# Graph-network kernel: 24-word list steps without unpacking, and selection matrices made two steps ahead

## The chip, the cores and the metric

The kernel runs on one core of one Trainium2 chip. The metric is device time in microseconds (us), of which the median of several executions is quoted. The profile is of one execution of its own.

## What is computed

The reference takes 50,000 nodes of 64 features and 25,000 edges (`src` random, `dst` skewed towards small numbers, sorted), and runs two graph networks with residuals around them:

```python
h = jnp.maximum(_layernorm(x, axis=-1), 0.0)
x = x + _L0_gnn_ref(h, edge_attr_64, src, dst, ...)
    # msg = h[src] + edge_feats; mean over the edges of each dst; two matmuls with batchnorm and relu
h = jnp.maximum(_layernorm(x, axis=-1), 0.0)
x = x + _L1_gnn_ref(h, edge_index, ...)
    # for l in range(3):
    #     out1 = seg_mean((h @ lin1_w[l].T)[src], dst, n)
    #     out2 = seg_mean((h @ lin2_w[l].T)[dst], src, n)
    #     h = relu(h @ root_w[l].T + root_b[l] + out1 + out2)
    # cat([x, h1, h2, h3]) @ final_w.T + final_b
```

All of it is float32. The costly part is the segment mean: seven of them are made, one in the first network and two in each of the three layers of the second.

## The kernel before

**Segment means by matmul.** Nodes are split into `T` = 400 tiles, edges (sorted by their tile) into `C` = 196 chunks of 128. A walk over both lists gives `PAIRS` = 595 pairs (tile, chunk). For each pair TensorE multiplies the chunk's 128 message rows of 64 features with a 128x128 selection matrix and adds the product at the tile's place in a ring of four PSUM banks (`ring`, 8 tiles a bank). Eight pairs are a **step**, so a segment mean has 75 steps (`HOTS`). Per step there are these parts:

- `Pairs.match` (L719), on VectorE: one comparison that writes the step's eight selection matrices `oh` from `kept_match`. There are three such buffers, so the match of step m waits until the pairs of step m-3 are done.
- `Pairs.add` (L724 to L742), on TensorE: it loads the step's eight list words into registers (L731), waits for the messages (`arrived`, L732), for a free PSUM bank (`free`, L733) and for the match (`hot`, L734), and issues eight fp32 matmuls (L740), each seen in the profile as two weight loads and two matmuls. A list word holds place, chunk offset and counts packed together; before each matmul TensorE's sequencer masks and shifts it.
- `Pairs.empty` (L744), on ScalarE: when a bank's eight tiles are complete, eight scaled copies (L750) move it to SBUF as means, and a copy (L753) clears it.
- `Gather.fetch` (L765), on GpSimd: one indirect DMA per chunk fetches its 128 rows. Four chunks are a group, and `arrived` counts whole groups. In each layer the second mean's gathers follow directly on the first's and reuse the same buffers.

**The first network** (`first_edges`): 75 steps of adds, and between them, for 49 of the steps, the ranking of the edges by their other end, of which TensorE does `Rank.prefix` (L289, L293) and VectorE `Rank.one_hot` (L282) and `Rank.read` (L302); each read is waited for by the next prefix matmul.

**A layer** (`layer_steps`) has two passes of 75 steps. `LAG` is 25. In the order written out in the program:

- First pass, TensorE: the pairs of step n, and from step 25 on `root(n-25)` (L899, four matmuls of 256 columns). VectorE: `match(n)`, and from step 27 on `add_root(n-27)` (L955, L956, L958).
- Second pass, TensorE: the pairs of step n; from step 28 on `product(n-28)` (L928, four matmuls of 256 columns; in the last layer L922, of 128); from step 25 on `turn(n-25)` (L910, four transposes). VectorE: from step 29 on `keep_products(n-29)` (L978, two copies out of PSUM; in the last layer `add_product`, L985, one addition), then `match(n)`, then `add_means(n-25)` (L963), then `keep_turned(n-27)` (L971).

The second pass on VectorE reads:

```python
for n in range(HOTS + 4):
    if LAG + 4 <= n:
        add_product(n - LAG - 4) if last else keep_products(n - LAG - 4)
    if n < HOTS:
        pr.match(dve, 1, n)
```

SyncE's queue loads and stores the tables of the layer (in the first pass 256 KB each of `t_tab`, `y_tab`, `z_tab` per step). Four names serve for the stretches of a layer below: the **early** steps (before step 25 to 28, nothing but pairs) and the **late** steps of each pass. `sorted_tables` makes the lists on VectorE, once for each direction.

## Time and profile before

| | us |
|---|---|
| median of 3 runs | 4586.64 (4581.75 to 4587.11) |
| the profiled execution's own time | 4573.96 |
| its span, first to last instruction | 4571.9 |
| TensorE matmul busy | 3634.6 (79%) |
| VectorE busy | 2447.9 (54%) |
| GpSimd busy | 1998.3 (44%) |
| ScalarE busy | 1173.3 (26%) |
| mean granted TensorE clock | 0.685 |

The busy shares are averages over stages with different limits, so they are to be read stretch by stretch. The edge part lies from 690 to 1176 us of the span, the layers from 1980 to 2868, 2868 to 3750 and 3750 to 4560 us. A busy TensorE in this profile is one with matmuls under way, whatever its clock; the granted clock is told beside it, as a share of 2.4 GHz.

### The profile page before, as it was taken

What the parts mean: (1) busy time and instruction counts of PE and PEld (TensorE: products, weight loads), DVE (VectorE), ACT (ScalarE), POOL (GpSimd) and SP (SyncE); (2) the same over time, 40 slices, a digit from 0 to 9 for tenths busy, and PEclk for the clock granted to TensorE, in tenths of its full rate; (3) what the DMA queues carried; (4) which work ended last, traced back from release to release, by engine and by line L of the source; (5) the groups of instructions that cost most, each with busy time, mean ns of one, the idle gap of its engine ahead of it and who ended that gap; (6) DMA issues with size and microseconds to landing.
All of it is one profiled execution on the core that took longest, in us unless ns stands there. A gap on an engine that the chain in (4) does not pass through costs nothing. (4 is left out here: it accounts for less than half of the span.)

```text
span 4571.9 us, 67253 instructions
## 1 busy us (share of the span) xinstructions
PE 3634.6 (79%) x14649; PEld 2703.8 (59%) x14649; DVE 2447.9 (54%) x5069; ACT 1173.3 (26%) x3754; POOL 1998.3 (44%) x1771
## 2 busy tenths in 40 slices
PE   6632328888898978769998888899987879998877
PEld 1100005555444336558887666788866668888777
DVE  9946965555333678635743434267334333763333
ACT  0001202222222446623332111233311113333221
POOL 0004748882000037757777000777760017777400
PEclk9865555555555988858966666599566675985655
DMA  0003432221443569815824332277243332862432
GB/s 18 19 19 96 140 119 40 43 47 31 127 144 93 139 158 318 285 44 176 263 85 121 114 120 104 62 232 252 53 132 111 120 119 57 266 208 63 117 102 81
DMA packets 318020, 553.18 MB, mean 121 GB/s; under 512 B 89101, under 2 KB 89419, under 8 KB 317627
## 3 DMA queue, kind: packets, MB, share of 16 engines
q1 hardware_dynamic: 228155, 471.47, 31.4%
q0 software_dynamic: 78400, 52.30, 6.6%
q10 hardware_dynamic: 11200, 25.91, 2.1%
q8 instruction: 162, 2.65, 0.2%
q14 instruction: 103, 0.84, 0.1%
HBM read 267.89 MB, written 281.55 MB: 120 GB/s over the span
## 5 line engine op out<-in xcount | busy, mean ns | idle before, releaser
L765 POOL DMA_INDIRECT layer_msg<-m_tab,kept_other x1176 | 1267.1, 1077 | 1086.0 <-POOLq L92 727.0
L740 PE MATMUL layer_ps_ring<-layer_msg,layer_oh 128*128 x7140 | 1465.3, 366 | 322.7 <-DVE layer_oh L719 250.4
L740 PEld LDWEIGHTS layer_ps_ring<-layer_msg,layer_oh 128*128 128x128 f32 x7140 | 1341.1, 267 | 483.2 <-issue 405.7
L750 ACT ACTIVATE layer_mean<-layer_ps_ring,kept_inv 128x64 f32<-128x64 f32 x2400 | 523.4, 329 | 1921.8 <-PE layer_ps_ring L740 1914.4
L719 DVE TENSOR_TENSOR layer_oh<-kept_lanes,kept_match 128x1024 f32<-128x1024 f32 x450 | 547.6, 1219 | 445.6 <-PE layer_ps_ring L740 445.6
L336 POOL DMA_INDIRECT sorted<-early_pay,early_spot x196 | 207.7, 1060 | 670.3 <-POOLq L92 610.9
L978 DVE COPY layer_m<-layer_ps_w 128x512 f32<-128x512 f32 x200 | 138.1, 691 | 509.8 <-PE layer_ps_w L928 509.3
L336 POOL DMA_INDIRECT sorted<-attr_attr,early_spot x196 | 193.5, 987 | 430.3 <-POOLq L92 370.9
L765 POOL DMA_INDIRECT msg_own<-h_tab,early_other x196 | 318.7, 1626 | 104.4 <-issue 59.1
L928 PE MATMUL layer_ps_w<-kept_wt,layer_rows_t 128*128 128x256 f32 x800 | 346.8, 610 | 0.3 <-DVE layer_m L978 0.2
L740 PE MATMUL edges_ps_ring<-msg_own,edges_oh 128*128 x1190 | 266.2, 405 | 69.8 <-issue 44.6
L740 PEld LDWEIGHTS edges_ps_ring<-msg_own,edges_oh 128*128 128x128 f32 x1190 | 247.3, 307 | 97.8 <-issue 92.9
L928 PEld LDWEIGHTS layer_ps_w<-kept_wt,layer_rows_t 128*128 128x128 f32 x800 | 245.6, 322 | 52.6 <-issue 1.6
L302 DVE SCALAR_TENSOR_TENSOR edges_junk<-early_iota,early_tile,edges_ps_rank 128x400 f32<-128x400 f32 x196 | 123.2, 630 | 191.8 <-PE edges_ps_rank L289 189.2
L750 ACT ACTIVATE edges_mean<-edges_ps_ring,kept_inv 128x64 f32<-128x64 f32 x400 | 87.2, 329 | 450.2 <-PE edges_ps_ring L740 450.2
L216 PE MATMUL ln_ps_count<-ln_oh_tile,ln_oh_lane 128*128 128x400 f16 x196 | 85.7, 515 | 143.4 <-DVE ln_oh_tile L211 143.4
L1226 PE MATMUL mix_ps_z<-mix_turn_sb,early_w 64*128 64x500 f32 x200 | 184.9, 1078 | 0.0
L753 ACT COPY layer_ps_ring<-layer_zeros 128x512 f32<-128x512 f32 x300 | 176.9, 590 | 9.5
L985 DVE TENSOR_TENSOR layer_m<-layer_ps_w,layer_y 128x512 f32<-128x512 f32 x50 | 34.6, 691 | 226.8 <-PE layer_ps_w L922 226.8
L899 PE MATMUL layer_ps_w<-kept_wt,layer_turned_in 128*128 128x256 f32 x600 | 149.9, 394 | 0.0
L899 PE MATMUL layer_ps_t<-kept_wt,layer_turned_in 128*128 128x256 f32 x600 | 146.0, 386 | 0.0
L216 PEld LDWEIGHTS ln_ps_count<-ln_oh_tile,ln_oh_lane 128*128 128x128 f16 x196 | 20.4, 104 | 208.4 <-DVE ln_oh_tile L211 204.6
(243 smaller groups left out, 4397.6 us busy)
## 6 DMA issues: line engine op xcount, KB each, us to landing
layer_y<-y_tab SPq DMA_DIRECT2D x200, 256.0 KB, 3.9
m_tab<-layer_m SPq DMA_DIRECT2D x100, 512.0 KB, 3.9
layer_turned_in<-t_tab SPq DMA_DIRECT2D x150, 256.0 KB, 3.9
y_tab<-layer_y SPq DMA_DIRECT2D x150, 256.0 KB, 2.8
z_tab<-layer_mean SPq DMA_DIRECT2D x150, 256.0 KB, 3.3
layer_z<-z_tab SPq DMA_DIRECT2D x150, 256.0 KB, 3.0
m_tab<-fin_m SPq DMA_DIRECT2D x50, 512.0 KB, 4.3
t_tab<-layer_rows_t SPq DMA_DIRECT2D x100, 256.0 KB, 3.0
```

What stands on the lines that cost most here:

```text
L216: self.nc.tensor.matmul(self.ps[i % 2][:, 0:T], self.oh_lane[:, i, :], self.oh_tile[:, i, :], start=not past(g, 1) and i < 2, stop=isinsta ...
L302: self.nc.vector.scalar_tensor_tensor(out=self.junk[:, i, :], in0=self.so.iota[:, 0:T], scalar=self.so.tile[:, self.d, c], in1=self.ps[i % ...
L336: self.nc.gpsimd.indirect_dma_start(out=self.so.tables[self.d], out_offset=bass.IndirectOffsetOnAxis(ap=self.so.spot[:, c:c + 1], axis=0), ...
L719: self.nc.vector.tensor_tensor(self.oh[:, at % 3], self.k.lanes[:, :].unsqueeze(1).to_broadcast([P, 8, P]), self.k.match[:, d, 8 * n:8 * n ...
L740: add = self.nc.tensor.matmul(self.ring[:, bass.ds(place, D)], self.oh[:, hot % 3, q, :], msg[:, bass.ds(chunk, D)], start=False, stop=Tru ...
L750: last = self.nc.scalar.activation(to[:, j * D:(j + 1) * D], self.ring[:, bank + j * D:bank + (j + 1) * D], ACT.Copy, scale=self.k.inv[:, ...
L753: self.nc.scalar.copy(self.ring[:, bank:bank + 512], self.zeros[:, :]).then_inc(self.free, 1)
L765: self.nc.gpsimd.indirect_dma_start(out=to(q), out_offset=None, in_=table, in_offset=bass.IndirectOffsetOnAxis(ap=index(q), axis=0), **({" ...
L899: at = nc.tensor.matmul(two[g % 2][:, q * 4 * D:(q + 1) * 4 * D], turned_in[:, g % AHEAD, q * P:(q + 1) * P], k.root(layer), start=True, s ...
L928: at = nc.tensor.matmul(ps_w[:, q * 4 * D:(q + 1) * 4 * D], rows_t[:, g % 3, q * P:(q + 1) * P], k.lin(layer + 1), start=True, stop=True)
L978: nc.vector.tensor_copy(m[:, g % 3, h * 512:(h + 1) * 512], ps_w[:, h * 512:(h + 1) * 512]).then_inc(m_kept, 1)
L1226: nc.tensor.matmul(ps_z[h][:, 0:H * Q], k.w1[:, :], tn.sb[:, s % 2, h * H * Q:(h + 1) * H * Q], start=True, stop=True).then_inc(made, 1)
```

## The change

Three things are changed.

1. **List.** A step's entry has 24 words in place of 8: eight places, eight chunk offsets, and the two counts to wait for, ready to use. `Pairs.add` loads 18 of them and only adds base addresses. The list is made by copies in place of shifts and ors.
2. **Matches.** In each layer `match` runs two steps ahead of its step and stands first in VectorE's step; matches 0 and 1 are made before the loop, and those of the second pass at the end of the first. In the edge part it runs one step ahead.
3. **Ranks.** In the edge part `one_hot(r+1)` comes before `read(r)`, and `read(r)` in the step of its prefix instead of one step later.

```diff
@@ -37,6 +37,7 @@
 BATCHES = (PAIRS + 3) // 4
 HOTS = (PAIRS + 7) // 8
 STEP = 8
+WORDS = 24
 STEPS = (PAIRS + STEP - 1) // STEP
 WIDE = STEPS * STEP
 LAG = (C + J - 1) // 8
@@ -440,7 +441,6 @@
         ring_i = s.sb("ring_i", [1, W], I32)
         chunk_i = s.sb("chunk_i", [1, W], I32)
         fours_i = s.sb("fours_i", [1, W], I32)
-        starts_i = s.sb("starts_i", [1, W], I32)
         last_i = s.sb("last_i", [1, G], I32)
         ps_m = [s.ps(f"m{h}", [P, 512]) for h in range(2)]
         ps_x = [s.ps(f"x{h}", [P, 512]) for h in range(2)]
@@ -499,13 +499,15 @@
                 nc.vector.tensor_scalar(tile_i[:, :], tile_i[:, :], 3, None, ALU.logical_shift_right)
                 ch.link(nc.vector.tensor_scalar(ring_i[:, :], ring_i[:, :], 8 * BANKS - 1, 6, ALU.bitwise_and, ALU.logical_shift_left))
                 by_step = lambda x: x.rearrange("p (b q) -> p b q", q=STEP)
-                nc.vector.tensor_tensor(by_step(ring_i[:, :])[:, :, STEP - 2], by_step(ring_i[:, :])[:, :, STEP - 2], by_step(tile_i[:, :])[:, :, STEP - 1], ALU.bitwise_or)
+                ch.link(nc.vector.tensor_scalar(tile_i[:, :], tile_i[:, :], 1 + d * G, None, ALU.add))
                 ch.link(nc.vector.tensor_scalar(fours_i[:, :], chunk_i[:, :], 2, None, ALU.logical_shift_right))
-                ch.link(nc.vector.tensor_tensor(by_step(ring_i[:, :])[:, :, STEP - 1], by_step(ring_i[:, :])[:, :, STEP - 1], by_step(fours_i[:, :])[:, :, STEP - 1], ALU.bitwise_or))
+                ch.link(nc.vector.tensor_scalar(fours_i[:, :], fours_i[:, :], 1 + d * CG, None, ALU.add))
                 for to, width in ((k.list[:, d], D), (so.first_list, W_ROW))[0:2 - d]:
-                    ch.link(nc.vector.tensor_scalar(starts_i[:, :], chunk_i[:, :], width, None, ALU.mult))
-                    ch.link(nc.vector.tensor_scalar(starts_i[:, :], starts_i[:, :], 11, None, ALU.logical_shift_left))
-                    ch.link(nc.vector.tensor_tensor(to[:, :], starts_i[:, :], ring_i[:, :], ALU.bitwise_or))
+                    by_words = to[:, :].rearrange("p (b w) -> p b w", w=WORDS)
+                    nc.vector.tensor_copy(by_words[:, :, 0:STEP], by_step(ring_i[:, :]))
+                    nc.vector.tensor_scalar(by_words[:, :, STEP:2 * STEP], by_step(chunk_i[:, :]), width, None, ALU.mult)
+                    nc.vector.tensor_copy(by_words[:, :, 2 * STEP], by_step(fours_i[:, :])[:, :, STEP - 1])
+                    ch.link(nc.vector.tensor_copy(by_words[:, :, 2 * STEP + 1], by_step(tile_i[:, :])[:, :, STEP - 1]))
 
                 dve.wait_ge(fetched, 16)
                 at = D if d == 0 else 0
@@ -728,15 +730,14 @@
         if n % (STEP // 8) == 0:
             i = n // (STEP // 8)
             why = "places and chunks are clamped where the list is made"
-            _, self.at = self.nc.values_load_multi_w_load_instructions(list_of[0:1, STEP * i:STEP * (i + 1)], engines=[t.engine], min_val=0, max_val=(1 << 25) - 1, skip_runtime_bounds_check_because=why)
-            t.wait_ge(self.arrived, (self.at[STEP - 1] & 63) + (1 + d * CG))
-            t.wait_ge(self.free, (self.at[STEP - 2] & 63) + (1 + d * G))
+            _, self.at = self.nc.values_load_multi_w_load_instructions(list_of[0:1, WORDS * i:WORDS * i + 2 * STEP + 2], engines=[t.engine], min_val=0, max_val=msg.shape[1], skip_runtime_bounds_check_because=why)
+            t.wait_ge(self.arrived, self.at[2 * STEP] & 127)
+            t.wait_ge(self.free, self.at[2 * STEP + 1] & 127)
         t.wait_ge(self.hot, hot + 1)
         for q in range(8):
             if 8 * n + q < PAIRS:
-                packed = self.at[8 * n % STEP + q]
-                place = self.within(packed & ((8 * BANKS - 1) * D), (8 * BANKS - 1) * D)
-                chunk = self.within(packed >> 11, msg.shape[1] - msg.shape[1] // C)
+                place = self.within(self.at[8 * n % STEP + q], (8 * BANKS - 1) * D)
+                chunk = self.within(self.at[STEP + 8 * n % STEP + q], msg.shape[1] - msg.shape[1] // C)
                 add = self.nc.tensor.matmul(self.ring[:, bass.ds(place, D)], self.oh[:, hot % 3, q, :], msg[:, bass.ds(chunk, D)], start=False, stop=True, skip_group_check=True)
                 if q % 4 == 3 or 8 * n + q == PAIRS - 1:
                     add.then_inc(self.done, 1)
@@ -806,17 +807,16 @@
             def _(dve):
                 pr.zero(dve)
                 rk.second_start(dve)
+                pr.match(dve, 0, 0)
+                rk.one_hot(dve, 0, 0)
                 for n in range(HOTS):
+                    if n + 1 < HOTS:
+                        pr.match(dve, 0, n + 1)
                     for r in range(CG):
                         if ranks_at[r] == n:
-                            rk.one_hot(dve, r, r % 4)
-                    pr.match(dve, 0, n)
-                    for r in range(CG):
-                        if ranks_at[r] == n - 1:
+                            if r + 1 < CG:
+                                rk.one_hot(dve, r + 1, (r + 1) % 4)
                             rk.read(dve, r, r % 4)
-                for r in range(CG):
-                    if ranks_at[r] == HOTS - 1:
-                        rk.read(dve, r, r % 4)
                 rk.spots(dve)
 
             @block.scalar
@@ -985,16 +985,18 @@
                     nc.vector.tensor_tensor(m[:, g % 4, :], ps_w[:, g % 2 * 512:g % 2 * 512 + 512], y[:, (G + g) % AHEAD, :], ALU.add).then_inc(m_kept, 1)
 
                 pr.zero(dve)
+                pr.match(dve, 0, 0)
+                pr.match(dve, 0, 1)
                 for n in range(HOTS + 2):
                     if n < HOTS:
-                        pr.match(dve, 0, n)
+                        pr.match(dve, (n + 2) // HOTS, (n + 2) % HOTS)
                     if n >= LAG + 2:
                         add_root(n - LAG - 2)
                 for n in range(HOTS + 4):
+                    if n + 2 < HOTS:
+                        pr.match(dve, 1, n + 2)
                     if LAG + 4 <= n:
                         add_product(n - LAG - 4) if last else keep_products(n - LAG - 4)
-                    if n < HOTS:
-                        pr.match(dve, 1, n)
                     if LAG <= n < HOTS:
                         add_means(n - LAG)
                     if LAG + 2 <= n < HOTS + 2:
@@ -1564,7 +1566,7 @@
         self.inv = s.sb("inv", [P, 2, T])
         self.other = s.sb("other", [P, 2, C], I32)
         self.match = s.sb("match", [P, 2, WIDE])
-        self.list = s.sb("list", [1, 2, WIDE], I32)
+        self.list = s.sb("list", [1, 2, STEPS * WORDS], I32)
         self.full = s.sb("full", [1, 2, G], I32)
 
         self.wt = s.sb("wt", [P, LAYERS * 4 * D + 2 * D + 2 * LAYERS * 2 * D])
@@ -1613,7 +1615,7 @@
 
             with Scope(nc, "msg") as m:
                 own = m.sb("own", [P, C, W_ROW])
-                so.first_list = m.sb("first_list", [1, WIDE], I32)
+                so.first_list = m.sb("first_list", [1, STEPS * WORDS], I32)
                 sorted_tables(nc, k, so, 0, own)
                 first_edges(nc, k, so, h_tab, own, mean_tab)
             mix_nodes(nc, k, h_tab, mean_tab, z_t)
```

TensorE's instructions of a step of a layer's first pass (ISA and REGISTER_ALU are register instructions of its sequencer). Before, the load, the two waits and the first pairs:

```order
L731 TENSOR_LOAD kept_list
L732 REGISTER_ALU x2
L733 REGISTER_ALU x2
L740 ISA
L740 REGISTER_ALU
L740 ISA
L740 MATMUL layer_ps_ring<-layer_msg,layer_oh 128x64
```

The same place now:

```order
L733 TENSOR_LOAD kept_list
L734 REGISTER_ALU
L735 REGISTER_ALU
L741 ISA
L741 MATMUL layer_ps_ring<-layer_msg,layer_oh 128x64
L741 ISA
L741 MATMUL layer_ps_ring<-layer_msg,layer_oh 128x64
```

There is one register instruction ahead of a matmul where there were three, and two ahead of the step's waits where there were four.

VectorE's instructions where the second pass of a layer comes to its late steps (`layer_oh` is the match, `layer_m` the products kept, `layer_rows_t` the turned rows kept). Before:

```order
L971 TENSOR_SCALAR layer_rows_t<-layer_ps_t 128x512
L719 TENSOR_TENSOR layer_oh<-kept_lanes,kept_match 128x1024
L963 TENSOR_TENSOR layer_mean<-layer_mean,layer_z 128x512
L971 TENSOR_SCALAR layer_rows_t<-layer_ps_t 128x512
L978 COPY layer_m<-layer_ps_w 128x512 x2
L719 TENSOR_TENSOR layer_oh<-kept_lanes,kept_match 128x1024
L963 TENSOR_TENSOR layer_mean<-layer_mean,layer_z 128x512
```

Now:

```order
L971 TENSOR_SCALAR layer_rows_t<-layer_ps_t 128x512
L721 TENSOR_TENSOR layer_oh<-kept_lanes,kept_match 128x1024
L963 TENSOR_TENSOR layer_mean<-layer_mean,layer_z 128x512
L971 TENSOR_SCALAR layer_rows_t<-layer_ps_t 128x512
L721 TENSOR_TENSOR layer_oh<-kept_lanes,kept_match 128x1024
L978 COPY layer_m<-layer_ps_w 128x512 x2
L963 TENSOR_TENSOR layer_mean<-layer_mean,layer_z 128x512
```

The match stands ahead of the copies and is that of a step two later.

## Rows read from the trace of the kernel before

**Rows 1.** Windows: stretch, length; busy (count) PE, PEld, DVE, ACT, POOL; clock, DMA share, GB/s

```profile
690.00:1176.00 486.00, 409.15 (x1575) 278.04 (x1573) 259.62 (x658) 114.36 (x441) 310.66 (x192) 0.56 0.23 40
2008.50:2088.90 80.40, 73.43 (x321) 69.77 (x320) 24.51 (x20) 31.04 (x119) 62.12 (x61) 0.50 0.13 26
2117.20:2292.30 175.10, 174.61 (x963) 150.41 (x963) 130.05 (x241) 64.67 (x250) 138.53 (x121) 1.00 0.82 264
2317.70:2402.20 84.50, 77.17 (x336) 73.34 (x336) 25.73 (x21) 32.68 (x126) 65.30 (x64) 0.50 0.15 33
2461.80:2827.20 365.40, 296.36 (x1120) 246.21 (x1120) 148.69 (x201) 63.01 (x243) 46.75 (x45) 0.68 0.35 118
...
4227.20:4539.60 312.40, 246.70 (x1121) 227.32 (x1120) 121.02 (x161) 63.02 (x243) 48.19 (x49) 0.59 0.36 103
```

**Rows 2.** Windows, L719 (the matches) alone: how many steps each stretch holds

```profile
2117.20:2292.30 175.10, 48.69 (x40) 1.00 0.82 264
...
2461.80:2827.20 365.40, 48.66 (x40) 0.68 0.35 118
...
4227.20:4539.60 312.40, 48.63 (x40) 0.59 0.36 103
```

**Rows 3.** Waits, late steps of a second pass: us in total, times, longest

```profile
DVE layer_m L978 <- PE layer_ps_w L928: 217.2, 81, 4.9
...
PE layer_ps_ring L740 <- DVE layer_oh L719: 68.6, 40, 1.9
```

**Rows 4.** Timeline of one late step of a second pass: start us, us, engine, what

```profile
2503.92 3.73 PE L928 MATMUL layer_ps_w<-kept_wt,layer_rows_t 128*128 128x256 f32 x8
...
2506.05 0.69 DVE L978 COPY layer_m<-layer_ps_w 128x512 f32<-128x512 f32 x1 [4.70 <-PE layer_ps_w L928]
...
2507.44 1.06 PE L910 MATMUL layer_ps_t<-kept_ident,layer_mean 128*128 128x128 f32 x4
...
2507.68 0.69 DVE L978 COPY layer_m<-layer_ps_w 128x512 f32<-128x512 f32 x1 [0.95 <-PE layer_ps_w L928]
2508.29 1.22 DVE L719 TENSOR_TENSOR layer_oh<-kept_lanes,kept_match 128x1024 f32<-128x1024 f32 x1
...
2509.43 0.68 DVE L963 TENSOR_TENSOR layer_mean<-layer_mean,layer_z 128x512 f32<-128x512 f32 x1
...
2510.02 1.12 PE L740 MATMUL layer_ps_ring<-layer_msg,layer_oh 128*128 x6 [1.52 <-DVE layer_oh L719]
```

**Rows 5.** Timeline, early and late steps of a first pass, weight loads

```profile
2045.08 3.49 PEld L740 LDWEIGHTS layer_ps_ring<-layer_msg,layer_oh 128*128 128x128 f32 x16 [0.47 <-issue]
...
2161.17 1.60 PEld L899 LDWEIGHTS layer_ps_t<-kept_wt,layer_turned_in 128*128 128x128 f32 x8
2162.99 2.84 PEld L740 LDWEIGHTS layer_ps_ring<-layer_msg,layer_oh 128*128 128x128 f32 x16 [0.22 <-issue]
```

**Rows 6.** Sequencer's register instructions of L740: ns min/median/max

```profile
L740 PEldq FUSED_REGOPS  x16: 42/58/73, 2366.0 to 2368.8; - x16
...
L740 PEldq ALU_OP  x8: 32/32/36, 2366.1 to 2368.7; - x8
```

**Rows 7.** Loads of list words (L731): ns min/median/max; in the layers, then late second pass

```profile
L731 PEldq TENSOR_LOAD <-kept_list x450: 587/594/1485, 1980.0 to 4551.8; - x150
...
L731 PEldq TENSOR_LOAD <-kept_list x40: 592/1177/1485, 2466.5 to 2823.3; - x40
```

**Rows 8.** Timeline, two gathers of a late first-pass step

```profile
2160.09 0.94 POOL L765 DMA_INDIRECT layer_msg<-m_tab,kept_other  x1 [0.30 <-issue]
...
2165.56 1.74 POOL L765 DMA_INDIRECT layer_msg<-m_tab,kept_other  x1 [0.30 <-issue]
```

**Rows 9.** Timeline of the edge part: last ranking matmul, then the adds of its step

```profile
869.68 0.48 PE L293 MATMUL edges_ps_rank<-edges_rank_oh,early_upto 128*128 128x400 f16 x1
...
871.23 3.00 PEld L740 LDWEIGHTS edges_ps_ring<-msg_own,edges_oh 128*128 128x128 f32 x16 [1.45 <-issue]
```

**Rows 10.** Timeline, last instruction that makes a list in sorted_tables

```profile
1966.58 0.77 DVE L508 TENSOR_TENSOR kept_list<-tables_starts_i,tables_ring_i 1x600 int32<-1x600 int32 x1
```

## The prediction

> **What bounds the kernel now.** I read the stretches first, then the waits of the longest, then one step of it on the timeline, then the sequencer. The chain of waits that ended last spreads over too many lines to help; the reader should cut the run by stage.
>
> The windows [rows 1] divided by the matches in them [rows 2] give the time of a step. Early steps take 80.4/20 = 4.02 us in a first pass and 84.5/21 = 4.02 in a second, at a granted clock of 0.50. Late steps of a first pass take 175.1/40 = 4.38 us at clock 1.00, TensorE busy throughout. Late steps of a second pass take 365.4/40 = 9.14 us at 0.68 (the second layer runs the same program), in the last layer 312.4/40 = 7.81 at 0.59. The edge part takes 486 us for 75 steps at 0.56.
>
> *Late second pass.* TensorE waited for the match 40 times in 40 steps, 68.6 us [rows 3], and VectorE for TensorE's product, 217.2 us: a ring. One step shows it [rows 4]: product ends, second copy at 2507.68, only then the match at 2508.29, then pairs at 2510.02, behind 1.52 us of idle matmul time. The product's eight matmuls took 3.73 us, the rate of the half clock (1.2 GHz).
>
> *Sequencer.* At half clock the 16 weight loads of a step's pairs take 3.49 us, 0.218 each; at full clock they take 2.84, or 0.178 [rows 5], though the array then needs only half of 0.218. A pair thus costs 0.355 us at full clock: its three register instructions and the issue [rows 6], about 0.1 us each. At half clock these hide behind 0.436 of array, but there the list's load (0.594 us, [rows 7]) and seven register instructions ahead of the first matmul are not hidden: 4.02 - 3.45 = 0.57 us a step.
>
> *GpSimd.* A gather takes 0.94 + 0.30 = 1.24 us, some 1.7 [rows 8]. The early stretch holds 61 in 20 steps, the late one 121 in 40 [rows 1], so 3.05 and 3.03 a step; what is left of the step, 0.24 and 0.63 us, is stall that comes once a step. A step needs 196/75 = 2.61 chunks. GpSimd could thus serve a step of 2.61 x 1.24 + 0.24 = 3.5 us early and 3.9 us late. That is the next bound.
>
> **The change, part by part.** All sums are against the profiled execution, 4573.96 us; the median of the runs is 4586.64, so I add 12.7 at the end.
>
> *No unpacking.* Per pair two of three register instructions go, per step two of the four ahead of the waits. The remaining one does more (four additions); I take 0.2 us a pair, from the 73 ns of the longest [rows 6] plus spacing. Its bounds are 0.1, and 0.355 if nothing were won. Below 0.218 it is hidden at either clock, so the pairs cost 8 x 0.218 = 1.75 us at full clock (0.355 x 8 = 2.84 before), and at half clock the sequencer gets over 1.5 us ahead within a step, enough for the load.
>
> *A load of 18 words in place of 8.* Rows show only 8-word loads: 0.594 us. Bounds: the same 0.59, if the cost is a round trip; 18/8 of it, 1.34, if it goes by words. I take 0.6 to 0.8, nearer the first, because the same eight words took 587 to 1485 ns, which follows the traffic and not the count. Either is covered where the sequencer is ahead. The Trainium skill speaks against this edit: "Runtime: NRT & Kernel Launch", section "Instruction fetch mechanics", gives about 200 ns per register; by it ten more words cost 2.0 us a step. The trace disagrees for eight words already (594 ns, not 1600). "DMA: Bandwidth & Descriptors", "Latency and other measured facts", gives a floor of about 600 ns for such a load, which the 587 ns minimum fits.
>
> *First pass.* Early: TensorE 3.45, GpSimd 3.5, so 3.5 in place of 4.02, over 28 steps 15 us. Late: roots 1.8 us (2161.17 to 2162.99, [rows 5]) plus pairs 1.75 is 3.55; VectorE's 130.05/40 = 3.25; the DMA queues, share 0.82 at 4.38 us, allow 3.6. GpSimd's 3.9 bounds: 3.88 in place of 4.38 over 47 steps, 23 us. Three layers: 38 x 3 = 115 us. I price the wait that is added: match n+2 now waits for the pairs of step n-1, and `add_root` stands behind it. From the end of those pairs, match 1.2 and four additions 1.35 make 2.6 us, while TensorE has a root and eight pairs, 3.5 us, before it needs them. It costs nothing; without that cover it would be at most 0.4 us a step.
>
> *Second pass, early.* 28 x (4.02 - 3.5) = 15 us, three times 44.
>
> *Second pass, late.* The match is two steps ready, so pairs follow the turns at once. TensorE's work is then continuous and of the late first pass's kind, eight pairs and four matmuls of 256 columns, plus four transposes. That kind ran at granted 1.00 when continuous [rows 1]; so I take the full clock. TensorE: pairs 1.75, product 1.8, turns half of 0.85, 4.0 us in all. VectorE: two copies 0.69, match 1.22, and additions and turned rows of 0.68 each, 3.96 us [rows 4], or 148.69/40 = 3.72 where they overlap [rows 1]. Behind the match's new wait stand copies and additions, but TensorE's next product comes over 2 us later. For two handshakes a step (the 0.95 us between the copies shows one) I add 0.4: 4.4 us, bounds 4.0 and 5.0. DMAs then carry 118 x 9.14/4.4 = 245 GB/s, under the 264 that were seen. Per layer 45 x (9.14 - 4.4) = 213, two layers 427, less 10 until the clock has risen: 417 us. Last layer: TensorE 1.75 + 0.9 + 0.4, VectorE 3.3; GpSimd, no longer far ahead, 3.9. At 3.95 us: 45 x (7.81 - 3.95) = 174 us.
>
> *Edge part.* Reads of ranks: VectorE waits for the prefix matmuls here, not they for an order on VectorE, so the move of ranks and the match one step ahead cost and give nothing; 0 to 10 us. Between the last ranking matmul and the adds lie 1.55 us [rows 9], load and register instructions; about 0.4 go, 49 times, and 0.5 in each of 25 steps without a ranking: 32 us. Bounds: 0, if the longer load eats it; 98, if the clock rises and GpSimd bounds (196 gathers of 310.66/192 + 0.30 = 1.92 us [rows 1], and 12 at the ends, 388 us).
>
> *Making the list.* Three more instructions for the first direction, one for the second, of 0.3 to 0.8 us [rows 10], on the path: +2 us.
>
> Sum: 115 + 44 + 417 + 174 + 32 - 2 = 780. 4574 - 780 + 13 = **3807 us**.
>
> **Rivals.**
> *A. The last layer stays at half clock.* Its product has only 128 columns, and early steps, pairs alone, were busy over 90% and still granted 0.50 [rows 1]. For it: this mixture is nearer to those. Against: even now the stretch is granted 0.59 on average. Its step would be 3.45 + 1.75 + 0.85 = 6.1 us, 45 x 2.15 = 97 us more: 3904.
> *B. All late second passes stay at half clock.* TensorE then needs 3.45 + 3.6 + 0.85 = 7.9, say 8.0 us. Gains: 115 + 44 + 2 x 45 x 1.14 + 45 x 1.71 + 32 - 2 = 369: 4218. Against it stands the late first pass at 1.00.
> *C. Slower: the load goes by words and is never covered.* Place: L731, ahead of every step. 433 loads at +0.74 us and 92 in the late second passes of layers one and two (1.18 us now, 2.65 then) make 455 us. The holes keep the clock low as in B, so 369 are gained: 86 slower, 4673. It decides from 0.70 us of uncovered extra a load. By the Trainium skill's 200 ns per register (the same page and section) it would be far past that point. Against: in a first pass the load already lies beside the roots.
> *D. The change does less than it says*, for a wait that I don't see (messages, DMA) takes the match's place in the ring: 4250 to 4500, say 4350.
>
> **How the numbers follow.** Chances: forecast 0.70, A 0.14, B 0.08, C 0.03, D 0.05. The forecast's own range is 3700 (edge part at full clock, late steps of 4.0) to 3870 (late steps of 5.0). Reaching into A with 5.0 us steps gives **3700 to 3990**, which leaves about 2 in 10 out. A change under 0.2%, about what a measurement of this kernel can tell, needs gains and losses that cancel: 0.01. Faster 0.96, slower 0.03.
>
> **What would show it.** Windows over late second passes: 4.4 us a step, clock near 1.00, no idle before L741 on the match (now 68.6 us). Late first passes: 3.9 us, GpSimd without idle but its 0.30. Early steps 3.5 at clock 0.50. Edge part near 454 us. TENSOR_LOAD of 18 words under 0.8 us in quiet stretches. The sum is wrong above all if late second passes show 0.5 to 0.7 of the clock with TensorE busy (B), or a new wait ahead of L741 or L928 (D).

## The result, and the profile after

The changed kernel takes 3888.16 us (median of 4 runs, 3884.02 to 3893.44) beside 4584.22 for the kernel before (4581.75 to 4587.11): a ratio of 0.8482, 95% interval 0.8467 to 0.8497. The forecast was 3807. The profiled execution took 3890.17 us, its span is 3888.2, and its mean granted clock 0.743 (0.685 before).

The windows of the changed kernel, all engines (length; busy and count of PE, PEld, DVE, ACT, POOL; clock, DMA share, GB/s), answer to [rows 1]:

```profile
690.00:1176.00 486.00, 386.47 (x1565) 262.67 (x1563) 262.24 (x661) 114.65 (x441) 320.56 (x193) 0.58 0.22 40
2010.00:2090.00 80.00, 70.73 (x326) 69.45 (x325) 24.50 (x20) 31.88 (x125) 63.85 (x54) 0.50 0.12 23
2110.00:2285.00 175.00, 161.11 (x1024) 137.59 (x1023) 139.40 (x258) 69.41 (x267) 136.10 (x128) 1.00 0.87 281
2300.00:2385.00 85.00, 82.22 (x393) 81.42 (x393) 34.24 (x36) 37.44 (x144) 69.36 (x52) 0.54 0.21 58
2410.00:2590.00 180.00, 166.46 (x1126) 149.13 (x1125) 147.52 (x202) 63.19 (x243) 113.22 (x103) 1.00 0.77 253
3700.00:3860.00 160.00, 136.32 (x1109) 127.67 (x1109) 119.00 (x158) 63.19 (x243) 104.82 (x98) 0.98 0.77 213
```

Windows of L721 (the matches) alone, which give the steps, answer to [rows 2]:

```profile
2110.00:2285.00 175.00, 52.67 (x43) 1.00 0.87 281
...
2410.00:2590.00 180.00, 49.10 (x40) 1.00 0.77 253
3700.00:3860.00 160.00, 47.77 (x39) 0.98 0.77 213
```

The late step of a second pass is 180/40 = 4.50 us at a granted clock of 1.00 (9.14 at 0.68 before); in the last layer 160/39 = 4.10 at 0.98 (7.81 at 0.59). Late steps of a first pass take 175/43 = 4.07 us. The edge part has not moved.

The whole account in us. Each stretch is measured from the first weight load of its first step's pairs to the same point of the next stretch; the edge part ends with its last weight load, a second pass with the first weight load of its last step:

| stretch | before | after | gained | forecast |
|---|---|---|---|---|
| edge part, 75 steps | 484.5 | 485.0 | -0.5 | 32 |
| first pass, 28 early steps, three layers | 349.1 | 349.5 | 0 | 45 |
| first pass, 47 late steps, three layers | 621.5 | 572.2 | 49 | 70 |
| second pass, early, three layers | 339.6 | 296.4 | 43 | 44 |
| second pass, late, layers 1 and 2 | 840.3 | 417.1 | 423 | 417 |
| second pass, late, last layer | 359.4 | 189.5 | 170 | 174 |

These add to 685; the first stretch begins 3 us later than before (forecast: 2, for the list), and 2 us are gained between the stretches. So the spans differ by 684 us, where 780 were forecast: most of the miss (32 and 45 us) lies in the two stretches that gained nothing.

Waits of the changed kernel, 2410 to 2590 us (us in total, times, longest), answer to [rows 3]:

```profile
DVE layer_oh L721 <- PE layer_ps_ring L741: 32.2, 40, 1.7
...
PEld layer_ps_ring L741 <- issue: 20.5, 30, 1.4
PE layer_ps_ring L741 <- issue: 8.2, 15, 0.9
PE layer_ps_ring L741 <- ACT layer_ps_ring L754: 5.3, 11, 1.1
```

The ring is open: there is no wait of L741 on the match among the longest (68.6 us before). VectorE, the one that was late, now waits 0.8 us a step for TensorE. What is left ahead of the pairs is "issue", TensorE's own sequencer. One such step on the timeline, beside [rows 4]:

```profile
2501.32 1.60 PEld L928 LDWEIGHTS layer_ps_w<-kept_wt,layer_rows_t 128*128 128x128 f32 x8
...
2501.58 1.23 DVE L721 TENSOR_TENSOR layer_oh<-kept_lanes,kept_match 128x1024 f32<-128x1024 f32 x1 [1.28 <-PE layer_ps_ring L741]
2502.70 0.94 POOL L766 DMA_INDIRECT layer_msg<-m_tab,kept_other  x1 [0.30 <-issue]
2502.72 1.33 DVE L978 COPY layer_m<-layer_ps_w 128x512 f32<-128x512 f32 x2
2502.94 0.57 PEld L910 LDWEIGHTS layer_ps_t<-kept_ident,layer_mean 128*128 128x128 f32 x4
...
2504.39 1.30 PEld L741 LDWEIGHTS layer_ps_ring<-layer_msg,layer_oh 128*128 128x128 f32 x11 [0.87 <-issue]
```

The match at 2501.58 is for a step two later. The pairs at 2504.39 wait for no other engine but come 0.87 us late. The reason stands in the loads of list words (L733; ns min/median/max), which answer to [rows 7]:

```profile
L733 PEldq TENSOR_LOAD <-kept_list x450: 1585/2128/3284, 1984.1 to 3871.4; - x150
L733 PEldq TENSOR_LOAD <-msg_first_list x75: 1586/1592/2015, 692.8 to 1176.6; - x75
```

A load of 18 words takes 1.59 us at least; the forecast had 0.6 to 0.8, with bounds of 0.59 and 1.34. Even the bound by words was too low.

### The profile page after: what moved, and what is told of

Read it like the earlier page. It is cut to its first block and busy times, and to the rows that moved or that the text cites. A ratio compares the mean times of both kernels' runs of the same rounds, so it can differ in the third digit from the quotient of the medians.

```text
span 3888.2 us, 57876 instructions
## 1 busy us (share of the span) xinstructions
PE 3077.6 (79%) x14649; PEld 2270.1 (58%) x14649; DVE 2446.1 (63%) x5072; ACT 1175.5 (30%) x3754; POOL 2088.3 (54%) x1771
## 5 line engine op out<-in xcount | busy, mean ns | idle before, releaser
L766 POOL DMA_INDIRECT layer_msg<-m_tab,kept_other x1176 | 1348.2, 1146 | 546.8 <-issue 329.6
L741 PE MATMUL layer_ps_ring<-layer_msg,layer_oh 128*128 x7140 | 1132.7, 330 | 161.1 <-issue 63.5
L741 PEld LDWEIGHTS layer_ps_ring<-layer_msg,layer_oh 128*128 128x128 f32 x7140 | 1091.5, 243 | 252.6 <-issue 250.7
L721 DVE TENSOR_TENSOR layer_oh<-kept_lanes,kept_match 128x1024 f32<-128x1024 f32 x450 | 550.4, 1225 | 666.0 <-PE layer_ps_ring L741 666.0
L766 POOL DMA_INDIRECT msg_own<-h_tab,early_other x196 | 327.0, 1669 | 104.8 <-issue 58.3
L741 PE MATMUL edges_ps_ring<-msg_own,edges_oh 128*128 x1190 | 245.5, 395 | 91.8 <-DVE edges_oh L721 70.1
L741 PEld LDWEIGHTS edges_ps_ring<-msg_own,edges_oh 128*128 128x128 f32 x1190 | 234.6, 303 | 111.9 <-issue 111.9
L928 PE MATMUL layer_ps_w<-kept_wt,layer_rows_t 128*128 128x256 f32 x800 | 197.8, 391 | 0.3
L928 PEld LDWEIGHTS layer_ps_w<-kept_wt,layer_rows_t 128*128 128x128 f32 x800 | 146.6, 193 | 18.4 <-issue 2.2
L721 DVE TENSOR_TENSOR edges_oh<-kept_lanes,kept_match 128x1024 f32<-128x1024 f32 x75 | 91.6, 1221 | 87.7 <-PE edges_ps_ring L741 87.7
L1268 DVE BATCH_NORM_STATS2 mix_stats<-mix_ps_z 128x500 f32 (+1 forms) x100 | 68.6, 686 | 116.1 <-PE mix_ps_z L1228 116.1
```

Of the source, the lines that this page charges most:

```text
L721: self.nc.vector.tensor_tensor(self.oh[:, at % 3], self.k.lanes[:, :].unsqueeze(1).to_broadcast([P, 8, P]), self.k.match[:, d, 8 * n:8 * n ...
L741: add = self.nc.tensor.matmul(self.ring[:, bass.ds(place, D)], self.oh[:, hot % 3, q, :], msg[:, bass.ds(chunk, D)], start=False, stop=Tru ...
L766: self.nc.gpsimd.indirect_dma_start(out=to(q), out_offset=None, in_=table, in_offset=bass.IndirectOffsetOnAxis(ap=index(q), axis=0), **({" ...
L928: at = nc.tensor.matmul(ps_w[:, q * 4 * D:(q + 1) * 4 * D], rows_t[:, g % 3, q * P:(q + 1) * P], k.lin(layer + 1), start=True, stop=True)
L1268: nc.vector.bn_stats(stats[0:parts, bass.ds(2 * g + h, 1), :].rearrange("p a b -> p (a b)"), ps[h][0:parts, 0:H * Q]).then_inc(counted, 1)
```

## What the runs tell apart

Two theories stood for the missing 96 us. **Load:** the load is dearer than forecast and stands uncovered in the edge part and in late steps. **Hold:** in a first pass's early steps GpSimd is the bound, and it is held up by the match. Ahead of these the two halves of the change are taken apart. Ratios are to the kernel before, with 95% intervals.

### The order alone, and the list alone

`matches_only` is the kernel before with VectorE's new order; `list_only` is the changed kernel with VectorE's old order (the two hunks of the diff on VectorE's loops undone, edge part and layers).

> The list of before with its 8 packed words and the unpacking, VectorE's new order of matches, one_hots and reads. Theory: the large gain is the ring of the late second pass being opened by the order of the matches. Then late second passes of layers 1 and 2 fall from 421 us to 235 to 260 (8 pairs at the sequencer's 0.355 us are 2.84, the product 1.8, the turns 0.4, the load 0.6 of which a part is covered: about 5.3 us a step) at a granted clock near 1.00, the last layer's from 360 to about 215; early steps stay at 4.02 us, the edge part at 484. Whole kernel about 4100 us (4050 to 4160). Rival: the holes come from the sequencer, which feeds the array too slowly, and keep the clock at half: then late second passes stay above 340 us and the kernel above 4300.

> The 24-word list without unpacking, VectorE's order of before everywhere. Theory: the ring stays, so late second passes of layers 1 and 2 stay at 400 to 425 us at a clock under 0.7 and waits of VectorE on the product near 200 us; the load of 1.6 us lies beside the wait for the match and costs nothing. Early steps of second passes 3.4 us (from 4.02), late steps of first passes about 4.1. First-pass early steps: if GpSimd is held up there by the match that starts together with the pairs' end (new order), the old order gives 3.5 us a step, 99 us a pass in place of 117; if the hold-up comes with the shorter step itself, they stay at 4.0. Whole kernel 4450 us in the first case, 4490 in the second. Rival: the new list gives nothing without the new order, for the longer load eats the register instructions saved: 4570 to 4600.

`matches_only`: 4041.1 us, ratio 0.8813 (0.8798 to 0.8828). Late second passes of layers 1 and 2 take 223 and 222 us (190/40 = 4.75 us a step, less than the 5.3 expected), the last layer's 208. Its window from 2460 to 2650 us holds 40 matches:

```profile
2460.00:2650.00 190.00, 189.27 (x1106) 164.04 (x1107) 144.89 (x197) 63.04 (x243) 54.23 (x51) 0.98 0.67 226
```

TensorE is busy throughout, at clock 0.98: the order opens the ring, whatever the list. It also has a price that was forecast at nothing: late steps of first passes went from 4.38 to between 4.57 and 4.60 us, 7 us a pass.

`list_only`: 4300.76 us, ratio 0.937 (0.9346 to 0.9393), 149 us less than the nearer of the two cases expected. Late second passes take 343 and 346 us, the last layer's 314. Its window over 35 such steps:

```profile
2450.00:2700.00 250.00, 195.74 (x969) 166.97 (x967) 129.40 (x174) 53.68 (x207) 87.55 (x83) 0.79 0.47 154
```

The ring is still there (between 2420 and 2590 us TensorE waits 33.5 us for the match, VectorE 86.1 for the product), but part of the stretch now runs at the full clock, where a turn of the ring takes 5.9 us and not 8.8 (the steps at a granted clock of 0.61). That the clock would move was the step that I missed; what raised it, the runs don't tell. First-pass early steps stay at 4.03 to 4.04 us, so it is not the new order that holds them up.

Order alone gives 543 us, list alone 283, both 696: some 130 us are gained by either. They lie in the late second passes, where the list alone gains 197 us, the order alone 547 and both 593; there each of the two raises the granted clock.

### The order in the edge part undone

> The changed kernel, but VectorE's order in the edge part as before (one_hot, match of the same step, reads one step late). Theory: the order there costs and gives nothing, since the prefix matmuls wait for reads and reads for prefix matmuls either way: the edge part keeps 484.6 us within 4, the kernel 3888 within 6. Rival: the new order gives some 30 us which the longer load takes away again: then the edge part is 510 us or more and the kernel 3915 or more. Second rival: the new order costs, and without it the edge part comes to the forecast 452.

3884.72 us, ratio 0.848 (0.8466 to 0.8494); edge part 487.2. Moving ranks and matches there gives and costs nothing that can be told: with the new order and the same load the edge part took 485.0, 478.5 (`light_match`) and 487.9 us (`match_halves`), with the old order 487.2 and 494.1 (`list_only`).

### What a load of list words costs

The load in two parts, with other sizes in each layer:

```diff
-            _, self.at = self.nc.values_load_multi_w_load_instructions(list_of[0:1, WORDS * i:WORDS * i + 2 * STEP + 2], engines=[t.engine], min_val=0, max_val=msg.shape[1], skip_runtime_bounds_check_because=why)
+            self.at = []
+            for part in parts:
+                _, some = self.nc.values_load_multi_w_load_instructions(list_of[0:1, WORDS * i + len(self.at):WORDS * i + len(self.at) + part], engines=[t.engine], min_val=0, max_val=msg.shape[1], skip_runtime_bounds_check_because=why)
+                self.at = self.at + list(some)
...
-                    pr.add(t, 0, n, msg, k.list[:, 0])
+                    pr.add(t, 0, n, msg, k.list[:, 0], ((6, 12), (8, 10), (1, 17))[layer])
```

> The changed kernel with the load of a step's 18 words split in two: 6 and 12 words in layer 1, 8 and 10 in layer 2, 1 and 17 in the last; the edge part keeps 18 in one. Theory: a load costs a fixed part and 0.10 us a word. From 0.587 us for 8 words and 1.586 for 18 the medians in early steps are -0.1 + 0.1 x words, at least some floor: 6 words 0.4 to 0.5, 10 words 0.79, 12 words 0.99, 17 words 1.49, 1 word 0.1 to 0.4. Rival: a floor near 0.59 up to 8 words (a round trip) and then one more such trip for every further group: 1, 6 and 8 words all 0.59, 10 and 12 words the same as each other (about 1.1), 17 and 18 the same. The kernel's time changes by less than 40 us, since splits add no more than one floor a step in the 130 or so steps where the load is not covered.

4534.4 us, ratio 0.9894 (0.987 to 0.9917): the split ate nearly all that the change had given, and both theories were wrong. The loads in the early steps of the three layers (ns: the minimum is that of the smaller part, the maximum that of the larger):

```profile
L735 PEldq TENSOR_LOAD <-kept_list x42: 814/1852/2887, 1994.0 to 2099.4; - x42
...
L735 PEldq TENSOR_LOAD <-kept_list x52: 595/837/1082, 2906.9 to 3012.5; - x52
...
L735 PEldq TENSOR_LOAD <-kept_list x49: 304/4042/4057, 3558.7 to 3699.9; - x49
```

One word 0.31 us, 8 words 0.60, but 6 words 0.82; 10 words that start at word 8 of an entry 1.07, but 12 words that start at word 6 took 2.88, and 17 that start at word 1 took 4.04. All seven sizes fit one rule, an estimate from these rows: a load that begins at a multiple of four words takes 0.10 us, 0.25 for each four words counted from its start and 0.235 for each word left over (18 words: 0.10 + 1.00 + 0.47 = 1.57); a load that begins elsewhere takes 0.235 for every word (12 words: 0.31 + 11 x 0.234 = 2.88; 17 words: 0.31 + 16 x 0.234 = 4.05). The last two are the only loads from another start, so no size was run from both kinds of start. In layer 2, with 8 and 10 words, the step is nearly what it was (4.11 us early and 4.13 late in a first pass): 0.60 + 1.07 is little more than 1.59. The rule makes a forecast of its own: 20 words should be cheaper than 18.

```diff
-list_of[0:1, WORDS * i:WORDS * i + 2 * STEP + 2]
+list_of[0:1, WORDS * i:WORDS * i + 2 * STEP + 4]
+nc.vector.tensor_copy(by_words[:, :, 2 * STEP + 2:2 * STEP + 4], by_step(ring_i[:, :])[:, :, 0:2])
```

> The changed kernel, but a step's load takes 20 words (two of them unused) in place of 18; one more short VectorE copy per list. Theory: a load goes in aligned groups of four words at 0.25 us and every word left over costs 0.235 us of its own, on 0.1 us (1 word 0.307, 8 words 0.598, 6 words 0.823, 10 words 1.073, 18 words 1.586; 12 words from an unaligned place 2.88 and 17 words 4.04, word by word). Then 20 words take 1.35 us, less than 18; the kernel gains 0.24 us in some 350 steps where the load is not covered, 50 to 85 us less than 3888. Rival: a load costs 0.1 us for each word; then 20 words take 1.79 us and the kernel loses up to 70 us.

3845.22 us, ratio 0.84 (0.8379 to 0.842): 43 us less than the changed kernel. The loads in an early stretch of a first pass:

```profile
L734 PEldq TENSOR_LOAD <-kept_list x24: 1357/1362/1956, 1996.5 to 2093.9; - x24
```

1.36 us for 20 words. The edge part fell by 16 us to 469.2 and late steps to between 3.78 and 3.85 us in first passes and 4.28 in second ones of layers 1 and 2. Early steps of second passes however rose from 3.41 to between 3.74 and 3.90 us: TensorE now waits for messages there too (five times, 8.9 us, from 2290 to 2370 us), as it does in first passes; of that more below.

### The load ahead of the ranking

In the changed kernel's edge part, the last load of rank's weights, then the pairs, then the load of list words between them:

```profile
872.16 0.10 PEld L294 LDWEIGHTS edges_ps_rank<-edges_rank_oh,early_upto 128*128 128x128 f16 x1 [0.79 <-DVE edges_junk L303]
874.24 0.93 PEld L741 LDWEIGHTS edges_ps_ring<-msg_own,edges_oh 128*128 128x128 f32 x4 [1.98 <-issue]
```

```profile
L733 PEldq TENSOR_LOAD <-msg_first_list x1: 1627/1627/1627, 872.2 to 872.2; - x1
```

It takes 1.63 of those 2.08 us. (The list of waits puts 64.6 us of this stretch, 700 to 1150 us, down to the match; with the edit below no wait for the match is left in it.) The edit:

```diff
                 for n in range(HOTS):
+                    at = pr.load(t, n, rows_of, so.first_list)
                     for r in range(CG):
                         if ranks_at[r] == n:
                             rk.prefix(t, r, r % 4)
-                    pr.add(t, 0, n, rows_of, so.first_list)
+                    pr.add(t, 0, n, rows_of, so.first_list, at)
```

> The changed kernel; in the edge part the load of a step's list words is issued ahead of the ranking matmuls of the step instead of behind them, elsewhere nothing changes. Theory: the forecast gain of the edge part was eaten by the load of 18 words (1.59 us in place of 0.59), which stands uncovered between the last ranking matmul and the adds in 49 steps and ahead of the adds in the others. With the load under the adds of the step before, up to 1.6 us go in each of 49 steps, 80 us, until GpSimd bounds with 196 gathers at 1.97 us, 386 and the ends: edge part 400 us (395 to 425) in place of 485, kernel 3805 (3800 to 3830). Rival: the edge part is bound by the chain of ranking matmuls and reads, or by GpSimd alone; the load comes beside it: 475 to 485, kernel 3880 to 3890.

3813.64 us, ratio 0.8326 (0.8307 to 0.8346), 74 us less. Edge part 414.2 in place of 485.0. Its window:

```profile
700.00:1080.00 380.00, 361.99 (x1443) 254.33 (x1442) 243.61 (x596) 107.65 (x414) 323.90 (x185) 0.53 0.27 48
```

TensorE is now busy 95% of it, GpSimd 323.90 + 185 x 0.30 = 379 of 380 us. With the load out of the way the edge part is 71 us shorter, more than twice the gain of 32 that was forecast for it. Of the two busy engines TensorE is the bound: in `combined`, below, GpSimd's 379 fall to 352 us and the edge part stays at 414.2.

### GpSimd held up by the match

A first pass's early step in the changed kernel, on the timeline:

```profile
2039.56 0.94 POOL L766 DMA_INDIRECT layer_msg<-m_tab,kept_other  x1 [0.30 <-issue]
...
2040.62 1.23 DVE L721 TENSOR_TENSOR layer_oh<-kept_lanes,kept_match 128x1024 f32<-128x1024 f32 x1 [2.19 <-PE layer_ps_ring L741]
...
2040.81 1.86 POOL L766 DMA_INDIRECT layer_msg<-m_tab,kept_other  x1 [0.30 <-issue]
...
2042.97 0.94 POOL L766 DMA_INDIRECT layer_msg<-m_tab,kept_other  x1 [0.30 <-issue]
2044.04 1.23 DVE L721 TENSOR_TENSOR layer_oh<-kept_lanes,kept_match 128x1024 f32<-128x1024 f32 x1 [2.19 <-PE layer_ps_ring L741]
2044.22 1.86 POOL L766 DMA_INDIRECT layer_msg<-m_tab,kept_other  x1 [0.30 <-issue]
...
2045.77 0.47 PE L741 MATMUL layer_ps_ring<-layer_msg,layer_oh 128*128 x1 [1.77 <-POOLq L56]
```

TensorE waits for the messages (POOLq L56 is the count of what arrived). Messages are counted in groups of four gathers, so the steps are uneven: of three steps two take 3.4 us and the third mostly 5.5, 4.03 in the mean. The gather that is under way when a match begins is not touched, the next one is: over both kernels' layers its median is 1.15 us where the match began 0.3 to 0.4 us after the gather before it (102 cases), 1.43 at 0.6 to 0.7 (75 cases), 1.86 at 1.0 to 1.1 (133 cases). A gather that comes up while a match runs ends 0.82 us after the match does, nearly its whole 0.94 us. What VectorE reads matters: 299 gathers of these layers came up during an addition with one input in PSUM (L955, L956, L985), and all took 0.94 to 0.95 us; the 35 that came up during one with both inputs in SBUF (L958, L963) took 1.28 and 1.38 in the median. The Trainium skill, page "SBUF — State Buffer", section "Who interferes with whom", has a VectorE instruction with two SBUF inputs (which the match is) contend with a GpSimd instruction that reads SBUF (a gather reads its row numbers there, `kept_other`), and infers that the making of descriptors is spared. The trace agrees with the first by these cases; it does not speak against the second, for a gather under way keeps its 0.94 us beside the match.

Before, the match began some 0.4 us in, every step, because three gathers just fitted a step of 4.02 us; that is the 0.24 us of the forecast. Now TensorE follows the arrivals, and of the 24 matches from 2000 to 2100 us 15 begin 0.97 us or more in; the mean hold is 0.71 us a step. Two experiments; in the first the early matches write one matrix in place of eight, in the second every match is cut in two:

```diff
-        self.nc.vector.tensor_tensor(self.oh[:, at % 3], self.k.lanes[:, :].unsqueeze(1).to_broadcast([P, 8, P]),
-                                     self.k.match[:, d, 8 * n:8 * n + 8].unsqueeze(2).to_broadcast([P, 8, P]), ALU.is_equal).then_inc(self.hot, 1)
+        for q in range(0, 8, 4):
+            half = self.nc.vector.tensor_tensor(self.oh[:, at % 3, q:q + 4], self.k.lanes[:, :].unsqueeze(1).to_broadcast([P, 4, P]),
+                                                self.k.match[:, d, 8 * n + q:8 * n + q + 4].unsqueeze(2).to_broadcast([P, 4, P]), ALU.is_equal)
+        half.then_inc(self.hot, 1)
```

> The changed kernel, but in steps 3 to 24 of every first pass the match writes only the first of its eight selection matrices (0.2 us in place of 1.22), so the means of those steps are not the reference's. Theory: in the changed kernel a first pass's early step is bound by GpSimd, whose next gather cannot go on while the match runs: a match that begins 1.07 us after a gather's start makes the next one last 1.86 in place of 0.94 us. Without the long match 50 gathers take 63 to 65 us (75.8 in the changed kernel), the early step falls from 3.96 to TensorE's own 3.45, the first 28 steps from 125.7 to about 113, and the kernel from 3888 to about 3850. Rival: the messages' landing (DMA latency of an indirect gather) or the load of 18 words sets the step; then it stays at 3.9 to 4.0 and the kernel at 3880 to 3895.

> The changed kernel with every match in two instructions of four selection matrices, 0.64 us each. Theory: the gather is held for the length of one VectorE instruction, not of the match; between the halves it gets in, so the worst hold falls from 0.92 to about 0.4 us. First-pass early steps 3.5 to 3.6 us (from 3.96), 50 gathers 66 to 70 us, kernel 3850 to 3870 (VectorE's 0.07 us more a match costs nothing in a late second step, where it waits 0.8 us a step). Rival: the second half follows at once and takes the port again before the gather, so that the hold stays 0.9 us and the kernel at 3885 to 3900.

`light_match`: 3849.3 us, ratio 0.8406 (0.8379 to 0.8432); early steps of first passes 3.41 us, 28 of them 103.4, 102.8 and 103.1 (117.5, 115.3 and 116.7 in the changed kernel; the 125.7 of the expectation is not found from this starting point). The load of 18 words is the same in it, so neither that nor the messages' landing set the step. `match_halves`: 3850.08 us, ratio 0.8409 (0.8389 to 0.843), 38 us less with nothing left out: early steps 3.61, 3.51 and 3.51. Its timeline (each pair of halves stands in one line):

```profile
2047.71 1.29 DVE L722 TENSOR_TENSOR layer_oh<-kept_lanes,kept_match 128x512 f32<-128x512 f32 x2 [2.12 <-PE layer_ps_ring L743]
2048.60 1.22 POOL L768 DMA_INDIRECT layer_msg<-m_tab,kept_other  x1 [0.30 <-issue]
...
2051.12 1.29 DVE L722 TENSOR_TENSOR layer_oh<-kept_lanes,kept_match 128x512 f32<-128x512 f32 x2 [2.12 <-PE layer_ps_ring L743]
2051.37 1.26 POOL L768 DMA_INDIRECT layer_msg<-m_tab,kept_other  x1 [0.30 <-DMA layer_msg<-m_tab,kept_other]
```

The second gather shown comes up in the first half of a match, ends 0.82 us after that half (2051.81) and goes on beside the second: its hold is 0.32 us in place of 0.92. The first one shown comes up in a second half and is held by what is left of it, 0.28 us. The mean hold falls from 0.71 us a step to 0.28, 0.23 and 0.19 in the three layers.

### All three, and the load further ahead

> The changed kernel with three edits together: every match in two halves, a load of 20 words in place of 18, and in the edge part the load ahead of the ranking matmuls. Apart they gave 38, 43 and 74 us. Theory: they act on different bounds (GpSimd's hold, the uncovered load, the load behind the ranking), so they add up, and the halves also take back what the shorter load lost in early steps of second passes (4.0 in place of 3.38 us, 11 us a pass, for the gathers there came late); in the edge part the shorter load gives nothing more once it is covered (16 us less). Sum: 3888 - 38 - 43 - 74 - 33 + 16 = 3716, range 3690 to 3740; early steps of both passes 3.4 to 3.5, late steps 3.85 and 4.25. Rival: once the rest is faster GpSimd bounds everywhere (784 gathers... two passes of 196 in a layer at 1.34 us are 525 us, the layer now takes 610) or the DMA queues (share 0.82 already) stretch the late steps: then no more than the largest two together, 3770 or more.

3702.36 us, ratio 0.8073 (0.805 to 0.8097), within 14 us of the sum. Its early steps are 3.51 to 3.53 and 3.41 us. In the last run the layers also issue the next step's load right behind a step's pairs:

```diff
+                at = pr.load(t, 0, msg, k.list[:, 0])
                 for n in range(HOTS):
-                    pr.add(t, 0, n, msg, k.list[:, 0])
+                    pr.add(t, 0, n, msg, k.list[:, 0], at)
+                    d, to = (n + 1) // HOTS, (n + 1) % HOTS
+                    at = pr.load(t, to, msg, k.list[:, d])
                     if n >= LAG:
                         root(n - LAG)
```

> The combined kernel, but in the layers the load for the next step is issued right behind a step's pairs, ahead of roots, products and turns, where it stands now ahead of the next pairs. Theory: what covers a load is the work that TensorE's sequencer has already handed to the array. Behind the pairs that is about 1 us (a pair's register instruction comes every 0.133 us, its two weight loads take 0.22), behind roots or products and turns about 1.8 us; so the move uncovers up to 0.4 us in each late step of some 280: 0 to 110 us slower than the combined kernel, likeliest 50, with no change in early steps. Rival: the load is better the earlier it stands, since the waits of roots and products come after it: faster by 20 us or more.

3636.93 us, ratio 0.7943 (0.7916 to 0.797): the rival was right, 65 us faster than `combined` where I expected 50 slower. Its windows over the late steps of a first pass, of a second one and of the last layer's second one:

```profile
2010.00:2160.00 150.00, 147.64 (x1001) 138.35 (x1001) 138.44 (x293) 65.37 (x252) 116.76 (x108) 1.00 0.96 315
...
2285.00:2450.00 165.00, 160.29 (x1097) 147.12 (x1096) 149.29 (x235) 61.88 (x240) 112.74 (x103) 1.00 0.82 271
3470.00:3610.00 140.00, 134.61 (x1140) 132.07 (x1139) 127.52 (x205) 65.10 (x252) 103.35 (x104) 0.98 0.85 251
```

Late steps are 3.6, 4.2 and 3.4 us (3.8, 4.3 and 4.0 in `combined`). I had put the cover behind the pairs at 1 us. In the trace the load begins when all 16 weight loads of the step's pairs are still ahead of the array (load at 2421.24, weight loads from 2421.33 to 2423.01), so it has 1.8 us of cover and more. Not all of the gain is the move: the two profiled runs are 83 us apart, of which late steps make 67 and the edge part, the same code in both, 17 (414.2 and 397.3 us, at granted clocks of 0.53 and 0.61). Why the clock differs there stays open.

## Why the forecast was right or wrong, point by point

- **The number.** The forecast's own range ended at 3870; 3888 lies 18 us beyond it. It lies in the stated range of 3700 to 3990 only because that was widened for rival A, which did not come. That is luck, and the two stretches that gained nothing are what it hides.
- **The ring, right.** The two terms that make most of the sum, 417 and 174 us, measured 423 and 170. `matches_only` shows the order doing it alone, and the clock at 0.98 to 1.00 speaks against rivals A and B. Where TensorE has holes again, the low clock is back: in `load_sizes`, with the new order but uncovered loads of 2.9 and 4.0 us, late second passes were granted 0.81 in layer 1 (2560 to 2860 us) and 0.67 in the last (4200 to 4480). The step of 4.4 us measured 4.50, but by another sum: VectorE (147.52/40 = 3.69 us) was not its bound, and weight loads wait 20.5/40 = 0.5 us a step behind the load of list words; "for two handshakes a step I add 0.4" stood in its place. With the load covered (`combined_ahead`) the step is 4.2 us.
- **No unpacking, right, and cheaper than priced.** A pair's one register instruction comes every 0.133 us, where "0.2 us a pair" was taken. Second-pass early steps gained 43 of 44 us; they take 3.41 us.
- **"A load of 18 words ... I take 0.6 to 0.8", wrong.** 1.59 us, past the upper bound. The step that failed is its reason: "the same eight words took 587 to 1485 ns, which follows the traffic and not the count". A spread at one size says nothing of how cost goes with size. Nor is it a price by the word: words go in fours where the load begins at a multiple of four. And 0.59 us is no floor, which the prediction saw in its 587 ns: one word took 0.31 us. By the 200 ns per register of the Trainium skill ("Runtime: NRT & Kernel Launch", section "Instruction fetch mechanics") 18 words would be an estimated 3.6 us and 8 words 1.6; measured are 1.59 and 0.59, so the figure does not hold for such a list in SBUF, and only the words outside a four come near it, at 235 ns. Rival C, whose mechanism this is, kept its place but not its end: the load is covered in early steps of second passes, and in late steps all but 0.5 to 0.7 us of its 2.2 to 2.5.
- **Edge part, 32 us, wrong by the same step.** Its lower bound ("0, if the longer load eats it") is what came. `edges_load_first` shows it. The new order there was rightly costed at nothing (`rank_undone`). The upper bound of 98 us rested on GpSimd; with the load moved 71 came, at TensorE's bound.
- **First pass early, 15 us a layer, wrong.** "GpSimd could thus serve a step of 2.61 x 1.24 + 0.24 = 3.5 us" took the hold for a constant. It depends on when the match begins within a gather: 0.24 us came of a step that three gathers just fill. The 2.61 gathers a step are the mean of a pass too; early steps take 8 in three steps, 2.67. The sum then gives 2.67 x 1.24 + 0.71 = 4.02 us, and 4.03 to 4.04 were measured; with the holds of `match_halves` it gives 3.59, 3.54 and 3.50, measured 3.61, 3.51 and 3.51. `light_match` and `match_halves` show it.
- **First pass late, 3.88 us forecast, 4.07 measured.** "GpSimd's 3.9 bounds" was the wrong bound. GpSimd has no idle there (136.10 + 128 x 0.30 = 174.5 of 175 us), but it makes 2.98 gathers a step where 2.61 are needed and has the pass's last one out 38 to 41 us ahead of its end. Two things stood in the sum too low. The load takes a median of 2.47 us there, and weight loads wait 30.8/43 = 0.7 us a step behind it. The new order, which "costs nothing", costs 0.2 us a step (4.57 to 4.60 beside 4.38 in `matches_only`), and in the changed kernel 6 to 7 us a pass in two of three layers (191.5 and 190.1 beside 184.5 and 184.1 in `list_only`; in the third layer `list_only` took longer, 197.0 beside 190.6, at a granted clock of 0.91). How it does that is not shown: TensorE waits for no match in `matches_only`; its load of eight words grew from a median of 0.80 to 0.92 us. With the load covered the step is 3.6 us at a DMA share of 0.96, which is the third bound of the forecast.
- **The list,** forecast 2 us, measured 3.

In the profiled pair the miss is 96 us: edge part 32, first passes early 45 and late 21, the rest nearly even. Between the medians it is 81, since the forecast had added 13 us for the median and the changed kernel's profiled run is 2 us above its own. The rivals A, B and D did not come.

## What to carry to other kernels

Before a cost is taken as flat, find it at two sizes, or keep the bound open above: here one size was known and the second was 2.7 times as dear. When a bound is lifted, the next engine's own rate must be worked out with its stalls at their worst phase, since a slow partner may be what kept them short. And where a sequencer must stop for something, put the stop where it has just handed over the most work: the load was covered behind the pairs and stood uncovered for 0.9 to 1.6 us in the steps shown above.

## What the runs showed of the hardware

- A register load by TensorE's sequencer from SBUF took 0.31, 0.82, 0.60, 1.07, 1.59 and 1.36 us for 1, 6, 8, 10, 18 and 20 words from a start at a multiple of four words, and 2.88 and 4.04 us for 12 and 17 words from another start. The estimate that fits them: 0.10 us, plus 0.25 for each four words, plus 0.235 for each word left over; from another start every word counts as left over. Beside DMA traffic of 250 to 280 GB/s 18 words took up to 3.28 us. In quiet early steps they took 1.59 us whether the match ran beside them or not.
- An indirect gather by GpSimd that comes up while VectorE runs a comparison of 128x1024 fp32 with both inputs in SBUF ends 0.82 us after it (0.94 us becomes 1.86 and more); one that is already under way is not touched, and neither is one beside an addition with an input in PSUM (299 cases). With two instructions of 128x512 the hold ended between them.
- TensorE's sequencer can be a whole step's 16 weight loads ahead of the array (`combined_ahead`, load at 2421.24 us).
